# First additions of six images formed by TensorE in PSUM, and four residuals read back, at the end of a transformer block kernel

## The chip, the cores and the metric

One core of one Trainium2 chip. The metric is the device time of one execution in microseconds, the median of several runs; a profiled execution of the same program gives the trace.

## What is computed

Sixteen images of 256 x 256 pass through three stages with residual additions: a three-level Haar transform with learned band weights, causal attention with 16 heads, and a recurrent gated layer whose "time" runs over the images.

```python
h = tok(x, ...)
h = h + attn(layernorm(h), Wq, Wk, Wv, Wo)
h = h + ffn(layernorm(h), wf, uf, bf, wi, ui, bi, wc, uc, bc, wo, uo, bo, in_c)
...
c_final, _ = lax.scan(step, c0, x)      # x is [16 images, 256 rows, 256], c is [256 rows, 256]
h = tanh(einsum('tbi,oi->tbo', x, wo) + c_final @ uo.T + bo)
```

So the last line can start only when the state `c_final` has passed all sixteen images. For every image it needs two additions around a tanh: the product `x @ wo.T` of the image plus `c_final @ uo.T + bo`, the same for all images, and after the tanh the residual `h` of the image.

## The kernel before

The sixteen images run through the program in slots, several in flight, and a hand-written order for each engine (tables such as `PE_LAST`, one name per step, with the slot behind the point) says what TensorE, ScalarE, VectorE, GpSimd and SyncE do next. Each image is held as 128 partitions x 512 floats (two tiles of 128 rows by 256 columns), 256 KB. Each engine works through its own list strictly in order; a `wait_ge` holds back everything behind it on that engine.

The change concerns what follows the tables. After the step `X.17` TensorE has formed the sixteen products `x @ wo.T`; ScalarE has copied each from PSUM into the SBUF tensor `xo` (L787). The state's last gates come from the step `G.17`, just before `X.17`; ScalarE evaluates them (L782) and VectorE forms the last state `c2` (L897, L900, semaphore `c_ready`).

Then, in order:

- TensorE multiplies `c2` by `w_all[UX]` (`by_token(1, ...)`, L1191, recorded on L1020) into bank 1 of the PSUM tensor `stage`.
- VectorE adds the bias row and writes `cu` into SBUF (L967, semaphore `cu_ready`; `cu` is the tensor `xn`).
- For each image in `LAST_ORDER` VectorE adds `cu` to `xo` (L985, `pre_ready`), ScalarE takes the tanh in place (L819, `tanh_ready`). So both the first additions and the second ones below are on VectorE.
- Six images, 0 to 5 (`ACCUMULATED = 6`), need no second addition on VectorE: their residuals were written to `out` in the middle of the program (L631), and GpSimd issues a copy that adds `xo` onto `out` in memory (L709, `accum_op=ALU.add`).
- For the other ten VectorE adds the residual (`add_kept`, L981, `summed`) and SyncE stores the sum (L647). The residuals of images 8 to 15 lie in `hidden`; those of images 6 and 7 are read back from `out` into `tok_t` (L643, `reloaded`), once `tok_t` is free.

`LAST_ORDER` is 0, 8, 1, 9, 2, 10, 3, 11, 4, 12, 5, 13, 14, 15, 6, 7; VectorE makes the second addition of an image two places after the first addition in this order:

```python
for n, k in enumerate(LAST_ORDER):
    at = slice(k * IMG, (k + 1) * IMG)
    dve.tensor_tensor(xo[:, at], xo[:, at], flat_cu, ALU.add).then_inc(pre_ready, 1)
    if n >= 2:
        add_kept(n - 2)
```

The PSUM tensors are `stage` (three banks of 128 x 512 floats), `s1` (two, for the row maxima of the scores), `s2` (two, for the scores) and `pv` (one).

Of the kernel before, what the change touches and what calls it, by code (L numbers as in the profile page):

```python
# [22 lines left out]
ALU = mybir.AluOpType  # L23
ACT = mybir.ActivationFunctionType
# [3 lines left out]
IMAGES = 16  # L28
# [6 lines left out]
IMG = TILES * D  # L35
# [28 lines left out]
SPLIT = WQ, WK, WV, WF, WI, WC, WX, UF, UI, UC = range(10)  # L64
WHOLE = WO, UX = range(2)
RING = 8
ACCUMULATED = 6
LAST_ORDER = (0, 8, 1, 9, 2, 10, 3, 11, 4, 12, 5, 13, 14, 15, 6, 7)
ADDED_ORDER = [image for image in LAST_ORDER if image >= ACCUMULATED]

S1_BANKS = 12
S1_RING = 2
S2_BANKS = 12
# [42 lines left out]
    K3.15 MT.15 Q3.15 KP_2.15 CHI.14 V.15 E_0.15 E_1.15 E_2.15 E_3.15 E_4.15 E_5.15 E_6.15 LN2.15 E_7.15  # L116
    E_8.15 HALF_0.15 E_9.15 XT2.15 E_10.15 E_11.15 F.15 MT.16 HALF_1.15 E_0.16 E_1.16 E_2.16 I.15 E_3.16
    G.15 E_4.16 E_5.16 CHI.15 E_6.16 E_7.16 E_8.16 HALF_0.16 E_9.16 LN2.16 E_10.16 E_11.16 X.15 XT2.16
    HALF_1.16 F.16 I.16 LN2.17 G.16 XT2.17 CHI.16 X.16 F.17 I.17 G.17 CHI.17 X.17""".split()
DVE_FIRST = """XT1.0 STATS1.0 DOTS_0.0 DOTS_1.0 DOTS_2.0 DOTS_3.0 DOTS_4.0 USC.1 SHIFT1.0 LOGITS.0 M_0.0 M_1.0 XT1.1 M_2.0  # L120
    M_3.0 SOFTMAX.0 M_4.0 M_5.0 M_6.0 M_7.0 M_8.0 M_9.0 M_10.0 M_11.0 NEG.1 M_0.1 M_1.1 M_2.1 M_3.1 M_4.1
    M_5.1 M_6.1 M_7.1 STATS1.1 M_8.1 M_9.1 HALF_0.1 SHIFT1.1 M_10.1 M_11.1 NEG.2 XT1.2 HALF_1.1 NORM.1
# [6 lines left out]
    M_10.14 M_11.14 NEG.15 C_1.14 WO.15 CLO.14 STATS2.15 M_0.15 M_1.15 SHIFT2.15 M_2.15 M_3.15 M_4.15 M_5.15  # L129
    M_6.15 M_7.15 M_8.15 M_9.15 XT2.15 M_10.15 M_11.15 NEG.16 HALF_0.15 C_0.15 HALF_1.15 NORM.15 C_1.15  # L130
    WO.16 STATS2.16 SHIFT2.16 CLO.15 HALF_0.16 XT2.16 HALF_1.16 NORM.16 C_0.16 WO.17 STATS2.17 SHIFT2.17
    C_1.16 XT2.17 CLO.16 C_0.17 C_1.17 CLO.17""".split()
POOL_FIRST = """FWD_0.0 FWD_1.0 FWD_2.0 FWD_3.0 FWD_4.0 FWD_5.0 FWD_6.0 FWD_7.0 FWD_8.0 FWD_9.0 FWD_10.0 FWD_11.0 RSTD1.0
    BWD_0.1 BWD_1.1 BWD_2.1 BWD_3.1 BWD_4.1 BWD_5.1 BWD_6.1 BWD_7.1 SPLIT_3.0 SPLIT_4.0 BWD_8.1 BWD_9.1
    BWD_10.1 BWD_11.1 BWD_12.1 BWD_13.1 BWD_14.1 BWD_15.1 MASK_0.1 MASK_1.1 MASK_2.1 MASK_3.1 MASK_4.1
# [55 lines left out]
def job_number(bank, of_slot=None, of_job=None):  # L191

    n = 1 if bank == JOB_BANK["SUM"] else 0
    for job, t in program("PE"):
        if job in JOB_BANK and JOB_BANK[job] == bank:
            if (t, job) == (of_slot, of_job):
                return n
            n += runs(t, job)
    return n
# [41 lines left out]
def build(nc, x, weights, tok_w, tok_b, col_b, bo, halves, out):  # L241
    ctx = ExitStack()
    with ctx:
# [6 lines left out]
        def sem(name):  # L250
            return ctx.enter_context(nc.semaphore(name))
# [3 lines left out]
        xo = sb("xo", [P, IMAGES * IMG])  # L255
# [34 lines left out]
        tok_x = sb("tok_x", [P, XW])  # L290
        tok_t = sb("tok_t", [P, XW])
# [14 lines left out]
        cu = xn  # L306
        ident = sb("ident", [P, P])
# [10 lines left out]
        stage = ps("stage", [P, 3, 512])  # L318
        s1 = ps("s1", [P, S1_RING, 512])
        s2 = ps("s2", [P, 2, 512])  # L320
        pv = ps("pv", [P, 2, S])
# [27 lines left out]
        hidden_in = [sem("hidden_in_even"), sem("hidden_in_odd")]  # L349
        stage_full = [sem("stage_full0"), sem("stage_full1"), sem("stage_full2")]  # L350
        stage_emptied = [sem("stage_emptied0"), sem("stage_emptied1"), sem("stage_emptied2")]
# [6 lines left out]
        s1_full, s1_emptied = sem("s1_full"), sem("s1_emptied")  # L358
        s2_full, probs_ready = sem("s2_full"), sem("probs_ready")
        probs_masked = sem("probs_masked")  # L360
        max_part1, max_parts_ready = sem("max_part1"), sem("max_parts_ready")
        pv_done, inv_ready, attn_ready = sem("pv_done"), sem("inv_ready"), sem("attn_ready")
# [7 lines left out]
        c_ready = sem("c_ready")  # L370
        cu_ready = sem("cu_ready")
        pre_ready, tanh_ready, summed = sem("pre_ready"), sem("tanh_ready"), sem("summed")
        reloaded = sem("reloaded")
        stored, accumulated = sem("stored"), sem("accumulated")

        block = ctx.enter_context(nc.Block())
# [180 lines left out]
        def move_hidden(sp, first_image, of_pair=range(2), tiles=range(TILES)):  # L557

            blocks = P // BR
            for i in of_pair:  # L560
                for tile in tiles:
                    off = (first_image % RING + i) * IMG + tile * D
                    for ch in range(2):
# [2 lines left out]
                                     tok_x[first:first + 2 * blocks - 1:2, :].rearrange("b (r c) -> b r c", c=BC))\  # L566
                          .then_inc(hidden_in[i], 16)

        def kept(image):

            if image < RING:
                return tok_t[:, (image - ACCUMULATED) * IMG:(image - ACCUMULATED + 1) * IMG]
            return hidden[:, (image - RING) * IMG:(image - RING + 1) * IMG]

        HIDDEN_DMAS = TILES * 2 * 16
# [11 lines left out]
        @block.sync  # L587
        def _(sp):
            sp.dma_start(tok_x[:, :], x[0]).then_inc(tok_in, 16)
            sp.dma_start(tok_weights[:, :], tok_w).then_inc(tokw_in, 16)  # L590
            sp.dma_start(logit_b[:, 0:1], tok_b[0:1].partition_broadcast(P)).then_inc(small_in, 16)
            sp.dma_start(logit_b[:, 3:LOGITS], tok_b[1:10].partition_broadcast(P)).then_inc(small_in, 16)
            sp.dma_start(half_col[:, :, :], col_b).then_inc(small_in, 16)
            sp.dma_start(side[:, :], halves).then_inc(small_in, 16)
            sp.dma_start(bo_row[:, :], bo.partition_broadcast(P)).then_inc(small_in, 16)
            sp.dma_start(w_raw[:, WQ:WF], weights[:, WQ:WF]).then_inc(qkv_in, 16)
            sp.dma_start(w_raw[:, WF:], weights[:, WF:len(SPLIT)]).then_inc(ffn_in, 16)
            sp.dma_start(w_all[:, :, :, :], weights[:, len(SPLIT):]).then_inc(rest_in, 16)
            sp.wait_ge(tok_step, TOK_STEPS)
            for i in range(2):  # L600
                move_hidden(sp, 0, [i], [0])
            for i in range(2):
                sp.wait_ge(hidden_in[i], HIDDEN_DMAS)
            sp.dma_start(tok_x[:, :], x[1]).then_inc(tok_in, 16)

            for name, n, slot in steps("SP"):
                if name == "PIX" and slot.pair and slot.par == 0 and slot.t > 0:

                    for i in range(2):
                        wait(sp, hidden_in[i], slot, lambda t: HIDDEN_DMAS * (t // 2 + 1))  # L610
                    sp.dma_start(tok_x[:, :], x[slot.t // 2 + 1]).then_inc(tok_in, 16)
                if name == "MT" and slot.middle:
                    wait(sp, mt_emptied, slot, lambda t: t)
                    sp.dma_start(q_stack[QK_ROWS:S2_ROWS, 1 - slot.par].rearrange("r h t -> r (h t)"),
                                 max_rows[:, :]).then_inc(max_stacked, 16)
                if name == "P" and slot.front:

                    part = n

                    if part < 2:  # L620
                        wait(sp, (q1_ready, q2_ready)[part], slot, lambda t: t + 1)
                    else:
                        emptied(sp, slot, "Q")
                    stack_part(sp, slot, q_stacked, q_parts, q_stack, Q_BLOCKS, part)
                    if part == 0:
                        wait(sp, k1_ready, slot, lambda t: t + 1)
                        stack_part(sp, slot, k_stacked, k_parts, k_stack, K_BLOCKS, part)
                if name == "SPILL" and slot.back and slot.t - 2 < RING:

                    emptied(sp, slot, "WO")  # L630
                    sp.dma_start(rows_of(slot.at(lambda t: t - 2)),  # L631
                                 residual(slot, 2).rearrange("p (i c) -> p i c", i=TILES)).then_inc(spilled, 16)
                if name == "PAIR" and slot.pair and slot.par == 1:
                    if slot.t + 1 >= RING:
                        wait(sp, spilled, slot, lambda t: 16 * spills_before(t))
                    tok_wait(sp, slot, TOK_STEPS)
                    move_hidden(sp, slot.at(lambda t: t + 1))


            sp.wait_ge(tok_step, TOK_STEPS * IMAGES // 2)  # L640
            sp.wait_ge(spilled, 16 * RING)
            for k in range(ACCUMULATED, RING):
                sp.dma_start(kept(k).rearrange("p (i c) -> p i c", i=TILES), rows_of(k)).then_inc(reloaded, 16)  # L643

            for n, k in enumerate(ADDED_ORDER):
                sp.wait_ge(summed, n + 1)
                sp.dma_start(rows_of(k), xo[:, k * IMG:(k + 1) * IMG].rearrange("p (i c) -> p i c", i=TILES))\  # L647
                  .then_inc(stored, 16)
            sp.wait_ge(stored, 16 * (IMAGES - ACCUMULATED))
            sp.wait_ge(accumulated, 16 * ACCUMULATED)  # L650

# [62 lines left out]
        def _(act):  # L714
# [100 lines left out]

            for n, k in enumerate(LAST_ORDER):
                at = slice(k * IMG, (k + 1) * IMG)
                act.wait_ge(pre_ready, n + 1)
                act.activation(xo[:, at], xo[:, at], ACT.Tanh).then_inc(tanh_ready, 1)  # L819


        @block.vector
        def _(dve):
# [158 lines left out]

            for n, k in enumerate(LAST_ORDER):
                at = slice(k * IMG, (k + 1) * IMG)
                dve.tensor_tensor(xo[:, at], xo[:, at], flat_cu, ALU.add).then_inc(pre_ready, 1)  # L985
                if n >= 2:
                    add_kept(n - 2)
            add_kept(IMAGES - 2)
# [4 lines left out]
        def _(pe):  # L993
# [49 lines left out]
            def by_token(b, terms):  # L1043

                for i in range(TILES):
                    last = product(stage[:, b, i * D:(i + 1) * D], terms(slice(i * P, (i + 1) * P)))
                last.then_inc(stage_full[b], 1)

            def whole_terms(xt, w):
                return lambda toks: [(xt[:, k, toks], w_all[:, w, k, :]) for k in range(KT)]  # L1050
# [135 lines left out]

            pe.wait_ge(stage_emptied[1], job_number(1))
            pe.wait_ge(c_ready, IMAGES + 1)  # L1190
            by_token(1, whole_terms(c2, UX))  # L1191


def _lay_out(inputs):
# [47 lines left out]
```

## Time and profile before

| | |
|---|---|
| median of 3 runs (lowest to highest) | 575.21 us (574.52 to 576.44) |
| profiled execution, its own time | 574.07 us |
| its span, first to last instruction | 572.3 us |
| mean granted TensorE clock | 0.962 of full speed |
| busy share: TensorE / VectorE / ScalarE / GpSimd | 84% / 76% / 55% / 50% |

In the rows further down a line is that of the kernel before (L1020 is a helper of all products), PE is TensorE's matmul, PEld its weight load, DVE VectorE, ACT ScalarE, POOL GpSimd, SP SyncE. A `q` behind an engine's name means its queue of issues. A busy time is that of recorded instructions; matmuls overlap one another, so the distance between two starts is less than the duration of one.

### The profile page before, as it was taken

The numbers are of one execution on the slowest core, as the hardware profiler recorded it, in microseconds if no ns is written. First come the engines' busy times: TensorE is split into PE (matmuls) and PEld (weight loads), VectorE is DVE, ScalarE is ACT, GpSimd is POOL, SyncE is SP. The second block draws the span as 40 slices with busy tenths as digits, with TensorE's granted clock in tenths as the row PEclk, the third lists the DMA queues.
The fourth block names the chain that finished last, engine by engine and source line by source line (L and its number), as shares of the span: only waits on it lengthen the run. The fifth ranks groups of instructions, "written<-read, shape, count | busy, mean of one in ns | idle before, by whom it ended". The sixth has DMA issues, their size and how long they took to land.

```text
span 572.3 us, 12408 instructions
## 1 busy us (share of the span) xinstructions
PE 480.6 (84%) x4457; PEld 400.7 (70%) x4472; DVE 435.2 (76%) x1582; ACT 314.0 (55%) x659; POOL 288.4 (50%) x484
## 2 busy tenths in 40 slices
PE   0068887999999999999999999998999998998840
PEld 0046666778787878787778878787878887677830
DVE  6757679777988798878887887879887778756266
ACT  0432366465747566565647465746565664654343
POOL 7355677855475636572675447464652230422022
PEclk9997699999999999999999989999999999999885
DMA  7442422060406250533126140614060404010029
GB/s 281 162 116 79 103 61 59 24 181 2 132 2 146 61 131 2 116 89 89 44 53 153 32 100 1 150 38 113 1 135 17 112 1 113 1 40 1 1 38 256
DMA packets 46989, 46.28 MB, mean 81 GB/s; under 512 B 5328, under 2 KB 45392, under 8 KB 46672
## 3 DMA queue, kind: packets, MB, share of 16 engines
q1 hardware_dynamic: 37808, 37.37, 24.0%
q10 hardware_dynamic: 7488, 6.56, 4.6%
q0 software_dynamic: 1632, 1.57, 1.8%
q8 instruction: 35, 0.57, 0.4%
q14 instruction: 26, 0.21, 0.1%
HBM read 9.56 MB, written 6.29 MB: 28 GB/s over the span
## 4 chain that ended last, share of the span: by engine, by line
PE 58%; DVE 20%; ACT 6%; issue 5%; POOL 5%; DMA 3%; SPq 2%; ACTq 0%; DVEq 0%
PE stage L1020 36%; PE s L1120 6%; PE pv L1165 6%; PE s L1146 4%; PE s L1117 3%; PE stage L1014 2%; POOL ln L536 2%; DVE row_max L927 2%; ACT xn L549 2%; SPq L581 2%; DVE xo L985 2%; DVE hidden L881 2%; DVE row_sum L953 1%; DMA tok_x<-x_in 1%; DVE bn L523 1%
## 5 line engine op out<-in xcount | busy, mean ns | idle before, releaser
L698 POOL TENSOR_SCALAR_AFFINE_SELECT probs<-probs 128x256 f32<-128x256 f32 (+1 forms) x192 | 100.1, 530 | 137.1 <-ACT probs L812 134.3
L812 ACT ACTIVATE probs<-s 128x512 f32<-128x512 f32 x192 | 107.6, 599 | 24.4 <-PE s L1146 22.6
L927 DVE TENSOR_REDUCE row_max<-s 128x2 f32<-128x512 f32 x128 | 83.9, 685 | 36.4 <-PE s L1120 36.3
L1020 PE MATMUL stage<-xt_hi,w_hi 128*128 128x256 f32 x320 | 98.8, 309 | 5.3 <-DVE c_lo L861 2.2
L1020 PE MATMUL stage<-xt_hi,w_lo 128*128 128x256 f32 x320 | 91.9, 287 | 0.0
L1020 PE MATMUL stage<-xt_lo,w_hi 128*128 128x256 f32 x320 | 91.7, 287 | 0.0
L782 ACT ACTIVATE gate<-stage,gate_b 128x256 f32<-128x256 f32 x96 | 40.3, 471 | 80.4 <-PE stage L1020 80.4
L1120 PE MATMUL s<-k_stack,q_stack 96*128 96x256 bf16 (+1 forms) x512 | 75.2, 254 | 6.1 <-DMA k_stack<-k_parts 2.3
L935 DVE CUSTOM_DVE_ANT_0 s<-s,mask_qk 128x128 f32<-128x128 f32 x256 | 65.6, 321 | 7.3 <-issue 7.2
L1020 PEld LDWEIGHTS stage<-xt_hi,w_hi 128*128 128x128 f32 x320 | 63.0, 197 | 10.0 <-issue 6.7
L1146 PE MATMUL s<-q_stack,k_stack 98*128 98x256 bf16 (+1 forms) x512 | 66.3, 251 | 3.0 <-ACT probs L812 1.5
L1020 PEld LDWEIGHTS stage<-xt_hi,w_lo 128*128 128x128 f32 x320 | 62.9, 197 | 0.3
L1020 PEld LDWEIGHTS stage<-xt_lo,w_hi 128*128 128x128 f32 x320 | 62.6, 195 | 0.0
L1165 PE MATMUL pv<-probs,v_pad 128*32 128x256 f32 (+1 forms) x1024 | 55.4, 335 | 2.9 <-POOL probs L698 2.9
L1120 PEld LDWEIGHTS s<-k_stack,q_stack 96*128 96x128 bf16 x512 | 43.3, 101 | 17.2 <-DMA q_stack<-q_parts 7.1
L1020 PE MATMUL stage<-c_hi,w_hi 128*128 128x256 f32 x192 | 54.6, 284 | 0.0
L1020 PE MATMUL stage<-c_hi,w_lo 128*128 128x256 f32 x192 | 54.5, 284 | 0.0
L1020 PE MATMUL stage<-c_lo,w_hi 128*128 128x256 f32 x192 | 54.4, 283 | 0.0
L1146 PEld LDWEIGHTS s<-q_stack,k_stack 98*128 98x128 bf16 x512 | 37.8, 100 | 14.9 <-ACT probs L812 4.3
L549 ACT ACTIVATE xn<-hidden,ln 128x256 f32<-128x256 f32 x64 | 34.9, 594 | 18.4 <-DVE ln L541 18.1
L1165 PEld LDWEIGHTS pv<-probs,v_pad 128*32 128x32 f32 x1024 | 27.2, 110 | 25.2 <-issue 8.3
L1020 PE MATMUL stage<-w_hi,xt_hi 128*128 128x256 f32 x128 | 39.6, 309 | 0.1
(130 smaller groups left out, 1152.8 us busy)
## 6 DMA issues: line engine op xcount, KB each, us to landing
q_stack<-q_parts SPq DMA_DIRECT2D x96, 128.0 KB, 3.2
k_stack<-k_parts SPq DMA_DIRECT2D x48, 128.0 KB, 3.2
k_stack<-k_parts ACTq DMA_DIRECT2D x48, 128.0 KB, 3.2
tok_x<-x_in SPq DMA_DIRECT2D x8, 512.0 KB, 3.3
hidden<-tok_x SPq DMA_DIRECT2D x60, 64.0 KB, 2.1
out<-xo SPq DMA_DIRECT2D x10, 256.0 KB, 4.8
out<-hidden SPq DMA_DIRECT2D x8, 256.0 KB, 2.7
xo<-weights_in SPq DMA_DIRECT2D x1, 1792.0 KB, 13.5
```

The costliest lines, as they stand in the source:

```text
L536: eng.tensor_tensor(ln[:, 1, :], ln[:, 0, :], neg_half[:, :], ALU.pow).then_inc(rstd_done[which], 1)
L549: last = eng.activation(xn[:, i, :], src[:, i, :], ACT.Identity, scale=ln[:, 1, i:i + 1], bias=ln[:, 2, i:i + 1])
L698: pool.affine_select(out=own_keys, in_=own_keys, compare_op=ALU.is_ge, fill=0.0, base=0, pattern=[[0, heads], [1, P]], channel_multiplier= ...
L782: last = act.activation(gate[:, g, m, :], bank(name)[:, m * S:(m + 1) * S], ACT.Tanh, scale=0.5 if name in "FI" else 1.0, bias=gate_b[:, g ...
L812: act.activation(probs[:, n % PROB_RING, :], s2[:, n % 2, :], ACT.Exp, scale=SCALE)\
L927: dve.tensor_reduce(row_max[:, 1, 2 * n - 8:2 * n - 6], s1[:, n % S1_RING, :].rearrange("p (h k) -> p h k", h=2), AX_X, ALU.max)\
L935: last = dve.tensor_tensor_reduce(at, at, mask_qk[:, :], 1.0, LOWEST, ALU.add, ALU.max, row_max[:, 0, 4 * n + m:4 * n + m + 1])
L1020: last = pe.matmul(dst, lhs, rhs, start=(clear and n == 0), stop=(n == len(terms) - 1), skip_group_check=not clear)
L1117: pe.matmul(by_head[:, :, P:S], ident_b[:, :], mask_qk[:, :].unsqueeze(1).to_broadcast([P, 2, P]), start=True, stop=False, skip_group_chec ...
L1120: last = pe.matmul(by_head[:, m, :], q_stack[0:QK_ROWS, slot.par, h, i * P:(i + 1) * P], k_stack[0:QK_ROWS, slot.par, h, 0:keys], start=(i ...
L1146: last = pe.matmul(by_head[:, m, :], k_stack[0:S2_ROWS, par, place(h), i * P:(i + 1) * P], q_stack[0:S2_ROWS, par, place(h), S - queries:S ...
L1165: last = pe.matmul(pv[32 * j:32 * (j + 1), which, S - queries:S], lhs, probs[:, b, m * queries:(m + 1) * queries], start=(which == 0 and i ...
```

## The change

TensorE takes over the first addition of images 0 to 5 (`BY_TENSOR = 6`). It multiplies the identity by `xo` of such an image into a PSUM bank that is free by then (`take_product`: two banks of `s1`, two of `s2`, `pv`, and bank 0 of `stage` for image 5), later multiplies the identity by `cu` into the same bank without clearing it, and ScalarE takes the tanh straight from PSUM. Five of the six products stand between `X.17` and the product of the last state, the sixth behind it. The number of images that end by accumulating copies falls from six to four; the residuals of images 4 and 5 are read back as well, so that four are read back, two into `tok_t` and two into `tok_x`. Two step names leave the tables.

```diff
-ACCUMULATED = 6
+ACCUMULATED = 4
+BY_TENSOR = 6
 LAST_ORDER = (0, 8, 1, 9, 2, 10, 3, 11, 4, 12, 5, 13, 14, 15, 6, 7)
+BY_VECTOR = [image for image in LAST_ORDER if image >= BY_TENSOR]
...
-    HALF_1.16 F.16 I.16 LN2.17 G.16 XT2.17 CHI.16 X.16 F.17 I.17 G.17 CHI.17 X.17""".split()
+    HALF_1.16 F.16 I.16 LN2.17 G.16 XT2.17 CHI.16 X.16 F.17 I.17 G.17 X.17""".split()
...
-    C_1.16 XT2.17 CLO.16 C_0.17 C_1.17 CLO.17""".split()
+    C_1.16 XT2.17 CLO.16 C_0.17 C_1.17""".split()
...
+        def sum_bank(image):
+
+            return (s1[:, 0], s1[:, 1], s2[:, 0], s2[:, 1], pv[:, :, :].rearrange("p a t -> p (a t)"), stage[:, 0])[image]
+
         def kept(image):
 
             if image < RING:
-                return tok_t[:, (image - ACCUMULATED) * IMG:(image - ACCUMULATED + 1) * IMG]
+                half = image % 2
+                return (tok_t, tok_x)[(image - ACCUMULATED) // 2][:, half * IMG:(half + 1) * IMG]
...
             sp.wait_ge(tok_step, TOK_STEPS * IMAGES // 2)
+            for i in range(2):
+                sp.wait_ge(hidden_in[i], HIDDEN_DMAS * IMAGES // 2)
             sp.wait_ge(spilled, 16 * RING)
             for k in range(ACCUMULATED, RING):
                 sp.dma_start(kept(k).rearrange("p (i c) -> p i c", i=TILES), rows_of(k)).then_inc(reloaded, 16)
...
             for n, k in enumerate(LAST_ORDER):
                 at = slice(k * IMG, (k + 1) * IMG)
-                act.wait_ge(pre_ready, n + 1)
-                act.activation(xo[:, at], xo[:, at], ACT.Tanh).then_inc(tanh_ready, 1)
+                if k < BY_TENSOR:
+                    act.wait_ge(tensor_sum_ready, k + 1)
+                    act.activation(xo[:, at], sum_bank(k), ACT.Tanh).then_inc(tanh_ready, 1)
+                else:
+                    act.wait_ge(pre_ready, BY_VECTOR.index(k) + 1)
+                    act.activation(xo[:, at], xo[:, at], ACT.Tanh).then_inc(tanh_ready, 1)
...
             for n, k in enumerate(LAST_ORDER):
                 at = slice(k * IMG, (k + 1) * IMG)
-                dve.tensor_tensor(xo[:, at], xo[:, at], flat_cu, ALU.add).then_inc(pre_ready, 1)
+                if k >= BY_TENSOR:
+                    dve.tensor_tensor(xo[:, at], xo[:, at], flat_cu, ALU.add).then_inc(pre_ready, 1)
                 if n >= 2:
                     add_kept(n - 2)
...
+            pe.wait_ge(s1_emptied, S1_BANKS * IMAGES)
+            pe.wait_ge(probs_ready, S2_BANKS * IMAGES)
+            pe.wait_ge(attn_ready, 2 * IMAGES)
+
+            def take_product(k):
+                pe.matmul(sum_bank(k), ident[:, :], xo[:, k * IMG:(k + 1) * IMG], start=True, stop=True)
+
+            for k in range(BY_TENSOR - 1):
+                take_product(k)
             pe.wait_ge(stage_emptied[1], job_number(1))
             pe.wait_ge(c_ready, IMAGES + 1)
             by_token(1, whole_terms(c2, UX))
+            pe.wait_ge(stage_emptied[0], job_number(0))
+            take_product(BY_TENSOR - 1)
+            pe.wait_ge(cu_ready, 1)
+            for k in range(BY_TENSOR):
+                pe.matmul(sum_bank(k), ident[:, :], cu[:, :, :].rearrange("p i c -> p (i c)"), start=False, stop=True,
+                          skip_group_check=True).then_inc(tensor_sum_ready, 1)
```

TensorE's list from the last records of `X.17` to its end, before (`w_all,c` is the product of the last state):

```order
L1020 MATMUL stage<-w_hi,xt_hi 128x256
L1020 MATMUL stage<-w_hi,xt_lo 128x256
L1020 MATMUL stage<-w_lo,xt_hi 128x256
L1020 MATMUL stage<-w_all,c 128x256 x4
L243 UNCONDITIONAL_BRANCH
```

and now (`xo,ident` is `take_product`, `xn,ident` adds `cu`):

```order
L1034 MATMUL stage<-w_lo,xt_hi 128x256
L1208 MATMUL s<-xo,ident 128x512 x4
L1208 MATMUL pv<-xo,ident 128x512
L1034 MATMUL stage<-w_all,c 128x256 x4
L1208 MATMUL stage<-xo,ident 128x512
L1219 MATMUL s<-xn,ident 128x512 x4
L1219 MATMUL pv<-xn,ident 128x512
L1219 MATMUL stage<-xn,ident 128x512
L245 UNCONDITIONAL_BRANCH
```

Five products on `xo` now stand between `X.17` and the product of the last state.

VectorE's list from the last state on, before (`xn` is written as `cu`; `xo<-xo,xn` is a first addition, `xo<-xo,hidden` a second):

```order
L900 SCALAR_TENSOR_TENSOR c<-gate 128x512
L967 TENSOR_TENSOR xn<-stage,bo_row 128x512
L985 TENSOR_TENSOR xo<-xo,xn 128x512 x4
L981 TENSOR_TENSOR xo<-xo,hidden 128x512
L985 TENSOR_TENSOR xo<-xo,xn 128x512 x2
L981 TENSOR_TENSOR xo<-xo,hidden 128x512
```

and now:

```order
L913 SCALAR_TENSOR_TENSOR c<-gate 128x512
L980 TENSOR_TENSOR xn<-stage,bo_row 128x512
L999 TENSOR_TENSOR xo<-xo,xn 128x512 x2
L994 TENSOR_TENSOR xo<-xo,hidden 128x512
L999 TENSOR_TENSOR xo<-xo,xn 128x512
L994 TENSOR_TENSOR xo<-xo,hidden 128x512
```

The first additions of images 0 to 5 are gone, so that the second addition of image 8 follows two first additions (images 8 and 9) and no longer four.

## Rows read from the trace of the kernel before

**Rows 1.** The page: span, then DMA busy tenths and rate in 40 slices.

```profile
span 572.3 us, 12408 instructions
...
DMA  7442422060406250533126140614060404010029
...
GB/s 281 162 116 79 103 61 59 24 181 2 132 2 146 61 131 2 116 89 89 44 53 153 32 100 1 150 38 113 1 135 17 112 1 113 1 40 1 1 38 256
```

**Rows 2.** Stretches: length, busy us (instructions) per engine, TensorE clock, DMA share, GB/s.

```profile
core 0: us, PE busy (x) PEld busy (x) DVE busy (x) ACT busy (x) POOL busy (x), PEclk, DMA share, GB/s
547.40:548.66 1.26, 0.16 (x2) 0.03 (x1) 1.08 (x2) 0.59 (x1) 0.00 (x0) 1.00 0.00 0
548.66:550.70 2.04, 1.97 (x8) 1.41 (x8) 0.03 (x1) 0.00 (x0) 0.00 (x0) 1.00 0.00 0
550.70:555.20 4.50, 0.00 (x0) 0.00 (x0) 4.47 (x8) 2.51 (x5) 1.79 (x2) 0.73 0.01 2
555.20:563.00 7.80, 0.00 (x0) 0.00 (x0) 7.80 (x14) 5.51 (x10) 5.63 (x5) 0.50 1.15 221
563.00:567.70 4.70, 0.00 (x0) 0.00 (x0) 4.13 (x7) 1.84 (x3) 0.00 (x0) 0.50 1.19 249
567.70:571.10 3.40, 0.00 (x0) 0.00 (x0) 0.00 (x0) 0.00 (x0) 0.00 (x0) 0.50 1.09 371
```

**Rows 3.** Timeline of the end: start us, us, engine line, what, [idle before <-releaser].

```profile
547.28 0.28 PE L1020 MATMUL stage<-w_lo,xt_hi 128*128 128x256 f32 x1
...
547.83 0.69 DVE L900 SCALAR_TENSOR_TENSOR c<-gate 128x512 f32<-128x512 f32 x1
...
548.66 1.97 PE L1020 MATMUL stage<-w_all,c 128*128 128x256 f32 x8 [1.11 <-DVE c L900]
...
550.67 0.69 DVE L967 TENSOR_TENSOR xn<-stage,bo_row 128x512 f32<-128x512 f32 x1 [2.15 <-PE stage L1020]
...
551.39 2.50 DVE L985 TENSOR_TENSOR xo<-xo,xn 128x512 f32<-128x512 f32 x4
...
552.12 2.44 ACT L819 ACTIVATE xo<-xo 128x512 f32<-128x512 f32 x4 [3.94 <-DVE xo L985]
...
553.41 3.85 POOL L709 DMA_DIRECT2D out<-xo  x3 [22.73 <-ACT xo L819]
...
554.52 14.15 SPq L647 DMA_DIRECT2D out<-xo  x10
...
565.85 1.28 DVE L981 TENSOR_TENSOR xo<-xo,tok_t 128x512 f32<-128x512 f32 x2
```

**Rows 4.** TensorE by line and shape, whole program: busy us, mean ns of one.

```profile
L1120 PE MATMUL s<-k_stack,q_stack 96*128 96x256 bf16 x256 | 49.2, 276 | 0.0
...
L1165 PE MATMUL pv<-probs,v_pad 128*32 128x256 f32 x512 | 41.4, 395 | 2.9 <-POOL probs L698 2.9
...
L1165 PE MATMUL pv<-probs,v_pad 128*32 128x128 f32 x512 | 26.1, 275 | 0.0
...
L1003 PE MATMUL stage<-k_parts,minus_ident_b 128*128 128x512 bf16 x32 | 12.3, 385 | 3.9 <-ACT k_parts L743 3.1 <-ACT k_parts L752 0.8
```

**Rows 5.** Groups by line and shape, 546 to 573 us.

```profile
L985 DVE TENSOR_TENSOR xo<-xo,xn 128x512 f32<-128x512 f32 x16 | 10.3, 681 | 0.0
...
L819 ACT ACTIVATE xo<-xo 128x512 f32<-128x512 f32 x16 | 9.9, 630 | 7.9 <-DVE xo L985 7.9
```

**Rows 6.** The residual reloads' line: ns min/median/max, first and last start us.

```profile
L643 SPq DMA_DIRECT2D tok_t<-out x2: 373/512/651, 501.9 to 502.3; - x2
```

**Rows 7.** DMA queues, 555 to 568 us: packets, MB, share of 16 engines.

```profile
q0 software_dynamic: 1616, 1.56, 79.0%
...
q1 hardware_dynamic: 1469, 1.42, 35.3%
```

**Rows 8.** Two stretches around an earlier pause of TensorE, columns as in rows 2.

```profile
533.00:535.70 2.70, 0.61 (x6) 0.38 (x4) 2.58 (x4) 1.69 (x3) 0.00 (x0) 1.00 0.00 0
535.70:538.90 3.20, 3.12 (x14) 3.15 (x15) 0.00 (x0) 0.00 (x0) 0.00 (x0) 0.50 0.00 0
```

More of the change, by code:

```diff
@@ L372, in build @@
         pre_ready, tanh_ready, summed = sem("pre_ready"), sem("tanh_ready"), sem("summed")
-        reloaded = sem("reloaded")
+        reloaded, tensor_sum_ready = sem("reloaded"), sem("tensor_sum_ready")
         stored, accumulated = sem("stored"), sem("accumulated")
```

## Prediction

> **What bounds the kernel now.** I read the page's DMA rows first, because the program ends with stores: the span is 572.3 us, and in the last of the 40 slices the DMA engines are busy as nowhere in the ten slices before it [rows 1]. Then the end in stretches [rows 2]. From 555.20 to 571.10 us the DMA share is never below 1.09: the engines have transfers of several queues open all the time. VectorE is busy without a gap up to 567, but stores go on for 4 us after it, at 371 GB/s from 567.70 to 571.10. That is 3.40 us x 371 GB/s = 1.26 MB, nearly five images of 0.262 MB, waiting when VectorE has made its last sum. So the end is set by the DMA engines: by the moment at which they get their first copy, and by the work that the sixteen copies make. The chain of waits ends on VectorE's additions; it follows semaphores and doesn't see that backlog.
>
> What comes ahead of the first copy is the timeline's to show [rows 3]. TensorE starts its last record of `X.17` at 547.28 and is then idle; `c2` is finished at 547.83 + 0.69 = 548.52; the state's product runs from 548.66 for 1.97; `cu` from 550.67; the first addition from 551.39; the first tanh from 552.12; GpSimd issues the first accumulating copy at 553.41. Each of these hangs on the one before it. Behind them VectorE makes 16 first and 10 second additions, a first one with 0.681 us on record and no idle time before it [rows 5], the last ending at 565.85 + 1.28 = 567.13: (567.13 - 551.39) / 26 = 0.605 us each.
>
> **The change, term by term.** *Five products in TensorE's idle time.* They stand before the state's product, and TensorE takes its list in order, so they cost what doesn't fit between `X.17` and `c2`. Price: the state's product is 4 matmuls in the code and 8 records in the trace [rows 3], so one 128x512 f32 matmul is two records. The 8 records take 1.97 us; with 0.395 for one, as another f32 product of 256 columns has it [rows 4], starts are (1.97 - 0.395) / 7 = 0.225 us apart, for 256 columns. Going from 128 to 256 columns makes an f32 record 395 - 275 = 120 ns longer; going from 256 to 512 columns makes a bf16 record 385 - 276 = 109 ns longer, half as much per column [rows 4]. So 256 columns more are 0.22 to 0.24 us in f32; I take 0.218, twice the bf16 step, since that step reaches up to 512 columns. That makes 0.44 us per record, **0.88 us per product**. Lower bound: a record of 512 columns as close as one of 256, 0.45 us per product. Upper bound: records that don't overlap, 0.395 + 0.218 = 0.61, so 1.2 us. The value taken is the one that follows from two kinds of record at the clock of this stretch, 1.00 in rows 2.
>
> `X.17`'s records of 256 columns in split weights are busy 0.28 and not 0.39; I put the first free start at 547.40. No row shows three semaphore waits that are already satisfied; I allow 0.1 us, between 0 and 0.14 (548.66 - 548.52, a wait that had to be served). Five products end at 547.5 + 4.4 = 551.9. The state's product moves from 548.66 to 551.9: **+3.24 us**. Only 548.66 - 547.4 = 1.26 us of the 4.4 are covered by TensorE's idle time. (Bounds: 547.4 + 2.25 = 549.65, +1.0; 547.54 + 6.1, +5.0.)
>
> *The sixth product* runs while VectorE writes `cu` (0.72 us from 550.67 to 551.39): it is issued about 0.15 us before that product's last record drains, so it is over when `cu` is. Nothing, at most 0.2.
>
> *The first tanh.* Before, it starts 552.12 - 551.36 = 0.76 us after `cu`. Now a matmul on `cu` stands there: 0.14 to serve the wait, 0.44 to the second record, 0.60 until that has ended, 0.03 to ScalarE: 1.21 us. **+0.45 us** (lower bound 0, with short records; upper 0.7).
>
> *The rest of the additions.* TensorE then delivers an image each 0.88 us; ScalarE needs one each two tanhs, 2 x 2.44 / 4 = 1.22 [rows 3], so TensorE stays ahead. ScalarE has the reserve: it waited 7.9 us for VectorE before [rows 5]. VectorE has 10 first and 12 second additions left, 22 x 0.605 = 13.3 instead of 15.7. But the second addition of image 8 follows two first additions now and waits for the second tanh: two additions end 1.2 after `cu`, the second tanh ends 1.21 + 1.24 = 2.45 after it. That gives back 1.2 of the 2.4 us. The last sum comes 3.24 - 1.2 = +2.0 us later, while a backlog remains; it doesn't decide.
>
> *Two accumulating copies become plain stores.* A plain image costs 0.262 MB / 371 GB/s = 0.71 us of the DMA engines [rows 2]. From 555 to 568 us the plain queue moved 1.42 MB, worth 1.42 / 0.371 = 3.83 us; the engines were full for 12.8 us, so 8.97 us are left for the 1.56 MB of the accumulating queue [rows 7], 5.95 images: 1.51 us each. The two together give 6 x 1.51 + 10 x 0.71 = 16.2 us against the 15.9 of rows 2. Two images fewer at the higher price: 2 x (1.51 - 0.71) = **-1.60 us**. Bounds: 0, if the accumulation was not what slowed the engines; -2.0, if the whole packet time counts, 79.0% of 13 us / 5.95 = 1.73 per image [rows 7]. The sums of images 8 and 9 also follow each other a little faster than before, worth 0 to -0.3; I take 0.
>
> *The reloads* of images 4 and 5 go out behind those at 501.9 and 502.3 us [rows 6], fifty us before their use, with SyncE's other work issued. Nothing; without that cover 2 x 0.71. SyncE's two new waits are for moves that ended long before. The two step names that leave the tables made no instruction: slot 17 fails the test `slot.t + 1 < SLOTS`.
>
> **Sum:** +3.24 + 0.45 - 1.60 = **+2.1 us**. The profiled execution took 574.07 us, its span 572.3; it would take 576.2. The median shown is 575.21, 1.1 above that execution, so I expect 577.3. No change means within 0.3%, 1.7 us, about what a measurement of this kernel can tell.
>
> **Rivals.** *A: long records stream closer.* If a record of 512 columns costs no more than one of 256 (the lower bound), the state's product moves by 1.1, the first tanh by 0, the copies give back 1.6: -0.5, 574.7, no change. For each product price p the total is about 6p - 3.2, so it is not slower by 0.3% below p = 0.82, and level at 0.53; to be faster by 0.3% p would have to be 0.25, under the lower bound. For it: no f32 record of 512 columns is in the trace. Against it: both steps of rows 4 grow with the columns. The Trainium skill (TensorE: Matmul & The Clock Gate, Back-to-back issue gap) gives about 81 ns per matmul for 128 columns and 131 for 512 in a sustained stream, less than in proportion; scaled by that, p would be an estimated 0.6 and the total +0.4. No run here shows it. Chance 0.14.
>
> *B: the accumulating copies don't matter.* If each image costs the DMA engines the same, nothing is given back: +3.7, 578.9. For it: each copy moves 256 KB. The Trainium skill (DMA: Bandwidth & Descriptors, Issuing engines are not separate DMA queues) says that transfers from all issuers share the same engines and that another issuer saves only issue time. Against it: the rate rises from 221 to 371 GB/s as the accumulating copies run out [rows 2]. Chance 0.10.
>
> *C: a slower clock under the copies.* After an earlier pause TensorE ran for 3.2 us at a granted clock of 0.50, 1.2 GHz [rows 8]. If its wait for `cu` did that, the matmuls on `cu` would take 1.76 each, ScalarE would wait for them, and the later accumulating copies would come about 1 us later: +3.1, 578.3. Against it: TensorE now works from `X.17` to its end with waits of a few tenths. Chance 0.07.
>
> *D: the end doesn't follow the DMA engines as I think*, and denser stores give more back: between -2 and 0. Chance 0.07.
>
> **Chances and range.** Forecast 0.62; its own error of about 0.5 us leaves a quarter of that within 0.3% (2.1 against 1.7). Slower: 0.46 + 0.10 + 0.07 = 0.63. Same: 0.16 + 0.14 + 0.03 = 0.33. Faster: 0.04, from D. The range goes from 575.3, which leaves out most of A and D, to 578.9, which takes in C and B.
>
> **What would show it.** In the changed profile: ten records on `xo` between `X.17` and the state's product, with starts 0.44 apart; that product starting near 551.9; first tanh 1.2 us after `cu`; VectorE idle about 1.2 us before the second addition of image 8; the DMA engines full from about 559 to 573. The forecast is wrong if the records lie 0.25 apart or less, if the state's product starts before 550.5, or if the DMA engines have pauses before the last store.

## The result

The changed kernel took 579.82 us in the median of 12 runs, against 574.87 for the kernel before: ratio 1.0062, 95% interval [1.0039, 1.0085], or +3.6 us. Two further comparisons of the same kernel gave 1.0015 [0.9991, 1.0038] and 1.0054 [1.0032, 1.0075]. Two of the three intervals leave out no change; taken together the changed kernel is slower, by about 2.5 us in the mean of the three. The forecast was +2.1. The two medians lie 4.95 us apart, more than the ratio says: seven of the changed kernel's twelve runs took 579.5 to 580.6 us, the other five 574.8 to 577.8, and the median falls among the seven.

The profiled execution took 580.12 us, its span is 578.4, 6.1 us more than in [rows 1]. Its timeline at the end, the lines that answer to [rows 3] (start us, us, engine line, what, idle before):

```profile
551.25 0.28 PE L1034 MATMUL stage<-w_lo,xt_hi 128*128 128x256 f32 x1
...
551.37 3.59 PE L1208 MATMUL s<-xo,ident 128*128 128x512 f32 x8
...
551.80 0.69 DVE L913 SCALAR_TENSOR_TENSOR c<-gate 128x512 f32<-128x512 f32 x1
...
554.80 1.02 PE L1208 MATMUL pv<-xo,ident 128*128 128x512 f32 x2
...
555.66 1.89 PE L1034 MATMUL stage<-w_all,c 128*128 128x256 f32 x8
...
557.58 0.69 DVE L980 TENSOR_TENSOR xn<-stage,bo_row 128x512 f32<-128x512 f32 x1 [5.10 <-PE stage L1034]
...
558.31 1.29 DVE L999 TENSOR_TENSOR xo<-xo,xn 128x512 f32<-128x512 f32 x2
...
558.33 3.70 PE L1219 MATMUL s<-xn,ident 128*128 128x512 f32 x8
...
559.49 0.60 ACT L829 ACTIVATE xo<-s 128x512 f32<-128x512 f32 x1 [7.34 <-PE s L1219]
...
560.64 0.69 DVE L994 TENSOR_TENSOR xo<-xo,hidden 128x512 f32<-128x512 f32 x1 [1.04 <-ACT xo L832]
...
560.75 5.11 POOL L718 DMA_DIRECT2D out<-xo  x4 [24.63 <-ACT xo L832]
...
561.36 11.85 SPq L656 DMA_DIRECT2D out<-xo  x10
...
571.48 1.28 DVE L994 TENSOR_TENSOR xo<-xo,tok_x 128x512 f32<-128x512 f32 x2
```

Here `X.17` begins its last record at 551.25, not 547.28: 3.97 us are lost before the change is reached. From that record on, the changed program does what it was forecast to do. The last state is finished at 551.80 + 0.69 = 552.49, 1.24 us behind the record, exactly as before. But TensorE has begun its five products at 551.37 and is through with them at 555.66, where the state's product starts, 3.0 us later than the 0.14 us behind the state that it had before. The first tanh starts 559.49 - 558.27 = 1.22 us after `cu`, before 0.76. VectorE waits 1.04 us for it before the second addition of image 8.

I call **tail** the time from the start of the last record of `X.17` to the end of the span. Before it was 572.3 - 547.28 = 25.0 us, now 578.4 - 551.25 = 27.15: **+2.1 us**, the forecast. The other 4.0 us lie ahead of it.

The same end in stretches, for [rows 2] (length, busy us per engine, TensorE clock, DMA share, GB/s):

```profile
551.37:555.66 4.29, 4.29 (x13) 1.90 (x12) 1.08 (x2) 0.58 (x1) 0.00 (x0) 1.00 0.01 4
561.50:562.50 1.00, 1.00 (x4) 0.51 (x3) 1.00 (x3) 1.00 (x3) 1.00 (x3) 1.00 0.21 75
562.50:570.00 7.50, 1.25 (x3) 0.19 (x1) 7.50 (x14) 4.93 (x10) 3.37 (x3) 0.82 1.13 219
570.00:572.50 2.50, 0.00 (x0) 0.00 (x0) 2.50 (x5) 1.05 (x2) 0.00 (x0) 0.50 1.17 266
572.50:577.30 4.80, 0.00 (x0) 0.00 (x0) 0.27 (x1) 0.00 (x0) 0.00 (x0) 0.50 1.06 374
```

TensorE keeps its full clock through the products. The DMA engines are full from 562.5 to 577.3 and move 374 GB/s after VectorE's last sum at 572.76: the copies still set the end.

The price of the products, for [rows 4] (busy us, mean ns of one):

```profile
L1208 PE MATMUL s<-xo,ident 128*128 128x512 f32 x8 | 3.6, 592 | 0.0
...
L1034 PE MATMUL stage<-w_all,c 128*128 128x256 f32 x8 | 1.9, 379 | 0.0
```

A record of 512 columns takes 592 ns, one of 256 takes 379: 213 ns more. Ten records fill 555.66 - 551.37 = 4.29 us: 0.43 apart, 0.86 us per product.

### The profile page after: what moved, and what is told of

It reads as the page before. It is cut to its first block, busy times and chain, and to the rows that moved or that the text cites. A ratio compares the mean times of both kernels' runs of the same rounds, so it can differ in the third digit from the quotient of the medians.

```text
span 578.4 us, 12471 instructions
## 1 busy us (share of the span) xinstructions
PE 495.7 (86%) x4496; PEld 406.4 (70%) x4496; DVE 432.6 (75%) x1578; ACT 313.2 (54%) x659; POOL 284.9 (49%) x482
## 4 chain that ended last, share of the span: by engine, by line
PE 60%; DVE 16%; ACT 5%; issue 4%; POOL 4%; SPq 4%; DMA 4%; DVEq 0%; ACTq 0%
PE stage L1034 36%; PE s L1134 6%; PE pv L1179 6%; PE s L1160 4%; SPq L588 3%; PE s L1131 3%; PE stage L1028 2%; DMA q_stack<-q_parts 2%; DVE row_max L940 2%; POOL ln L538 2%; ACT xn L551 2%; DVE hidden L894 1%; DMA tok_x<-x_in 1%; DVE xo L994 1%; PE stage L1017 1%
## 5 line engine op out<-in xcount | busy, mean ns | idle before, releaser
L1134 PE MATMUL s<-k_stack,q_stack 96*128 96x256 bf16 (+1 forms) x512 | 76.4, 257 | 8.3 <-DMA q_stack<-q_parts 3.7
L1160 PE MATMUL s<-q_stack,k_stack 98*128 98x256 bf16 (+1 forms) x512 | 67.7, 255 | 3.1 <-ACT probs L821 1.5
L1179 PE MATMUL pv<-probs,v_pad 128*32 128x256 f32 (+1 forms) x1024 | 57.0, 342 | 2.7 <-POOL probs L707 2.7
```

Source lines behind the costliest of these rows:

```text
L1134: last = pe.matmul(by_head[:, m, :], q_stack[0:QK_ROWS, slot.par, h, i * P:(i + 1) * P], k_stack[0:QK_ROWS, slot.par, h, 0:keys], start=(i ...
L1160: last = pe.matmul(by_head[:, m, :], k_stack[0:S2_ROWS, par, place(h), i * P:(i + 1) * P], q_stack[0:S2_ROWS, par, place(h), S - queries:S ...
L1179: last = pe.matmul(pv[32 * j:32 * (j + 1), which, S - queries:S], lhs, probs[:, b, m * queries:(m + 1) * queries], start=(which == 0 and i ...
```

## The experiments

Nine comparisons, the first being the result, of twelve runs each, six of e4 and five of e6. Each line gives the ratio to the kernel before, timed on the same chip in the same comparison, and from the run's own trace the start of the last record of `X.17` and the tail.

| run | ratio, 95% interval | `X.17` at, us | tail, us |
|---|---|---|---|
| before | | 547.28 | 25.02 |
| changed | 1.0062 [1.0039, 1.0085] | 551.25 | 27.15 |
| e1, changed again | 1.0015 [0.9991, 1.0038] | 549.31 | 26.89 |
| e7, changed a third time | 1.0054 [1.0032, 1.0075] | 551.19 | 27.21 |
| e2, idle products | 0.9996 [0.9976, 1.0016] | 551.04 | 24.96 |
| e8, clock kept | 0.9991 [0.9965, 1.0016] | 550.63 | 24.97 |
| e4, six copies | 1.0075 [1.0054, 1.0096] | 547.05 | 28.95 |
| e5, four copies alone | 0.9982 [0.9962, 1.0001] | 547.59 | 24.01 |
| e3, products spread | 0.9978 [0.9956, 1.0001] | 548.82 | 24.18 |
| e6, spread, two copies | 0.9926 [0.9903, 0.9950] | 544.82 | 22.68 |

The tail is the same within 0.3 us wherever the program of the tail is the same; the place of `X.17` moves over 6 us, and late and early ones are found among the old programs and among the new. Each line's trace is one execution.

### Where do the four microseconds ahead of the tail come from?

**e1 and e7** are the changed kernel, unchanged.

> The changed kernel once more, unchanged. The tail (from the start of the last record of X.17 to the end of the span) was 25.0 us before and 27.15 us after the change; the profiled run lost another 4.0 us ahead of it. Theory C (the part ahead of the tail varies from run to run, and the change has no hand in it): the tail is again 27.1 us within 0.3, and the median lands near +2 us. Theory P (the changed program is slower ahead of the tail as well): median +3 to +4 us, and the tail's start again 2 us or more later than before.

> The changed kernel a third time, since its medians were +4.9 and +1.2 us against before while its tail was 2.1 and 1.9 us longer. Theory C (ahead of the tail every run loses 1.55 us in some slots where TensorE waits and its clock falls, by chance): tail 27.0 us, median between +1 and +4, pooled near +2. Theory P: median again above +3.5.

Measured: tails of 26.89 and 27.21 us, ratios 1.0015 and 1.0054, medians +1.2 and +2.1 us. The tail repeats, the rest doesn't. But in e1 `X.17` came 2.0 us late again, one of the two signs that I had asked of Theory P, and two of the three ratios stand for more than +3 us. So a kernel is needed that has the old program ahead of the tail.

**e2** adds twelve matmuls behind the state's product of the kernel before; nobody reads their sums.

```diff
             by_token(1, whole_terms(c2, UX))
...
+            for k in range(6):
+                pe.matmul(banks[k], ident[:, :], w_all[:, UX].rearrange("p k c -> p (k c)"), start=True, stop=True)
+            pe.wait_ge(cu_ready, 1)
+            for k in range(6):
+                pe.matmul(banks[k], ident[:, :], cu[:, :, :].rearrange("p i c -> p (i c)"), start=False, stop=True,
+                          skip_group_check=True)
```

> The kernel before, with twelve matmuls of the new shape added to TensorE behind the state's product; nothing reads their sums, and no other engine's list changes. Tests whether more TensorE instructions at the end change what goes before. Theory C: same time as before (within 1 us), tail 25.0 us. Theory P, if the longer TensorE program is the cause: +1.5 to +4 us, all of it ahead of the tail.

Measured: ratio 0.9996, tail 24.96, and still `X.17` at 551.04 in its profiled run, as late as in the changed kernel. Its program up to there is that of the kernel before, which had 547.28. So a profiled run can be 3.8 us late ahead of the tail without the change; and matmuls in the tail that nobody waits for cost nothing.

**e8** puts two such matmuls behind `XT2.17` of the kernel before, where TensorE waits for `c_lo`.

```diff
                 elif slot.has(name):
                     job_matmuls(slot, name)
+                    if name == "XT2" and slot.t == SLOTS - 1:
+                        pe.wait_ge(s1_emptied, S1_BANKS * IMAGES)
+                        for k in range(2):
+                            pe.matmul(s1[:, k], ident[:, :], w_all[:, UX].rearrange("p k c -> p (k c)"), start=True,
+                                      stop=True)
```

> The kernel before with two matmuls on weights behind XT2.17 whose sums nobody reads, in the 2.15 us that TensorE waits for c_lo; only that. In the profile of before F.17 then ran 14 of its records at half the clock, and from one X copy to the next took 12.77 us; it was 11.3 us where the clock stayed. Theory: F.17 always at full clock, last slot 11.3 us, median 0 to 1.5 us below before (by how often before loses it); tail 25.0 us unchanged.

Measured: ratio 0.9991, tail 24.97, last slot 11.31 us. That is what the theory said, and it isn't shown by it. The half clock of [rows 8] comes back in e2, which has the same program up to there: its last slot took 12.81 us, for 12.77. But the last slot took 11.3 us also in the changed kernel's three profiles, in e4 and in e5, which wait for `c_lo` as long (2.14 to 2.16 us, the kernel before and e2 2.17 and 2.16) and have nothing behind `XT2.17`. The first records of F.17 in e2 and in the changed kernel (columns as above):

```profile
539.40:542.60 3.20, 3.09 (x15) 3.12 (x16) 0.00 (x0) 0.00 (x0) 0.00 (x0) 0.52 0.00 0
...
541.20:544.40 3.20, 3.18 (x26) 3.20 (x27) 0.00 (x0) 0.03 (x1) 0.00 (x0) 1.00 0.00 0
```

Two of two profiles with the old program have the half clock there, and none of the five with the same wait and the new one, which differs ahead of the tail by SyncE's waits and at most two reloads. Whether that is chance or the change's doing is not shown; if it is the change's, it is a gain of 1.5 us and not the loss that is looked for.

The profile of e8 shows, too, what the late runs lose. TensorE's clock in one slot of e8 (columns as above):

```profile
155.00:157.00 2.00, 1.52 (x17) 1.33 (x18) 1.90 (x12) 1.52 (x4) 1.90 (x4) 1.00 0.00 1
157.00:159.00 2.00, 2.00 (x23) 0.94 (x21) 2.00 (x14) 1.58 (x5) 0.81 (x2) 0.54 0.00 0
159.00:161.00 2.00, 2.00 (x18) 1.88 (x17) 1.69 (x14) 1.15 (x3) 0.89 (x2) 0.61 0.04 8
161.00:163.00 2.00, 2.00 (x19) 2.00 (x19) 1.53 (x7) 0.17 (x1) 0.00 (x0) 1.00 0.00 0
```

and in the same slot of the kernel before:

```profile
152.40:154.40 2.00, 1.25 (x14) 1.03 (x14) 1.42 (x10) 1.01 (x3) 2.00 (x4) 1.00 0.03 10
154.40:156.40 2.00, 1.78 (x28) 1.27 (x29) 2.00 (x16) 2.00 (x6) 1.23 (x3) 1.00 0.00 0
156.40:158.40 2.00, 2.00 (x23) 1.98 (x21) 1.96 (x15) 1.40 (x4) 0.63 (x2) 1.00 0.03 8
158.40:160.40 2.00, 2.00 (x20) 1.93 (x19) 1.61 (x9) 0.41 (x2) 0.26 (x1) 1.00 0.00 0
```

In e8 TensorE has just paused for 0.88 and 0.48 us, and the granted clock is 0.54 and 0.61 for four microseconds (1.2 GHz for most of them); the slot, from one copy of `X` to the next, takes 32.34 us; in the kernel before TensorE pauses for 0.47 and 0.89 us at the same places, keeps 1.00, and the slot takes 30.80. Of the slots of this kind the kernel before, e1, e3 and e5 had one at 32.4 us, e2 and e4 two, the changed kernel, e7 and e8 three each, e6 none. Each costs 1.55 us; the first copy of `X`, too, comes anywhere from 105.99 to 109.81 us. Together they make most of the spread of the third column. Each run's mean granted clock was kept too, and the runs without a trace point the same way. Of the 29 runs of the kernel before beside e7, the four at 0.965 took 573.6 to 573.9 us, the three at 0.957 575.9 to 577.9, the one at 0.947 579.9; of the changed kernel's twelve runs in the result, the seven slowest are the seven at 0.964 and below. Why the clock falls behind the same pauses in one execution and not in another stays open; no run shows that the change has a hand in the late slots, and e2 and e8 show that they need none.

### What do the parts of the change cost?

**e4** takes back the smaller number of accumulating copies and leaves TensorE's part.

```diff
-ACCUMULATED = 4
+ACCUMULATED = 6
```

> The changed kernel with six accumulating copies again and two reloads; TensorE's part stays. Theory 'copies priced 1.51 and 0.71 us': 1.6 us longer than the changed kernel, tail 28.7 us. Rival (the accumulating copies don't matter to the DMA engines): tail 27.15 us as in the changed kernel.

Measured: tail 28.95, ratio 1.0075. The three profiles of the changed kernel have 27.1 in the mean, so two images are worth 1.87 us; the rival, that the kind of copy doesn't matter, falls. (The two kinds also differ in who issues them, GpSimd or SyncE; no run separates that from the accumulating.) Against the kernel before, which has as many copies of each kind, e4 loses 3.9 us: 2.95 up to `cu`, 0.46 up to the first tanh, and 0.5 that I had not in the sum. In the traces' packets this 0.5 is a difference of two: the first packet comes 2.77 us after the first tanh and not 3.24, which gives back 0.47, but from the first packet to the last it is 17.15 us and not 16.21 (16.10 and 16.18 in e2 and e8), 0.94 more for the same copies. The order of the copies differs most one microsecond after their start. In the changed kernel:

```profile
DMA packets 83, 0.08 MB, mean 85 GB/s; under 512 B 0, under 2 KB 83, under 8 KB 83
...
q0 software_dynamic: 83, 0.08, 105.7%
```

and in the kernel before, at the same distance from its start:

```profile
DMA packets 230, 0.24 MB, mean 236 GB/s; under 512 B 0, under 2 KB 230, under 8 KB 230
...
q0 software_dynamic: 114, 0.12, 72.7%
...
q1 hardware_dynamic: 116, 0.12, 43.5%
```

(packets, MB, share of 16 engines). Now the first store comes early, is done, and the accumulating copies are alone: 85 GB/s. Before, they had a store beside them there: 236 GB/s. That microsecond is not the loss by itself, for the early store had moved 0.26 MB in the one before it. The first six microseconds, in the kernel before and then in e4:

```profile
q0 software_dynamic: 759, 0.74, 85.3%
q1 hardware_dynamic: 550, 0.53, 31.2%
...
q0 software_dynamic: 574, 0.56, 72.8%
q1 hardware_dynamic: 737, 0.72, 37.9%
```

Both have moved 1.3 MB, but e4 has 0.18 MB more of accumulating copies left, the dearer kind: an estimated 0.18 / 0.262 x 0.94 = 0.65 us, most of the 0.94. So the denser order, which I put at 0 to -0.3, seems to have cost 0.5 us. That is what is left over of one trace; no run changes the order alone, and this cause is argued, not shown.

**e5** is the other half of the change: four accumulating copies, and all first additions on VectorE.

```diff
-BY_TENSOR = 6
+BY_TENSOR = 0
...
-            for k in range(BY_TENSOR - 1):
-                take_product(k)
...
-            take_product(BY_TENSOR - 1)
-            pe.wait_ge(cu_ready, 1)
...
```

> Only the half of the change that has nothing to do with TensorE: four accumulating copies and four reloads, all first additions on VectorE (28 additions there). Theory (both the DMA work and VectorE's last sum bound the end): the state's product starts as before; the copies give back 1.8 us (28.95 - 27.0 in the runs with six and four copies), but VectorE's last sum comes at 28 x 0.605 = 16.9 us after cu instead of 15.8, and the last store needs about 3 us and the end 1 us behind it: 20.9 us from cu to the end as before, tail 25.0 us, at best 24. Rival (DMA work alone): tail 23.2 us.

Measured: tail 24.01, 1.0 less than before, at the good end of what I allowed, since the last store and the end took 2.95 us and not 4; in time 0.9982 [0.9962, 1.0001], not clear of no change. Its last sums (timeline):

```profile
566.27 2.78 SPq L656 DMA_DIRECT2D out<-xo  x4
...
567.36 1.29 DVE L994 TENSOR_TENSOR xo<-xo,tok_x 128x512 f32<-128x512 f32 x2
```

The last sum ends at 568.65 and the span at 571.6, 2.95 us later; in the kernel before it is 5.2 us. The DMA share falls to 0.73 between 567.7 and 568.7 us, before the last stores. So here VectorE's last sum bounds the end, not the DMA engines' work alone, for which I expected a tail of 23.2: the reason why the copies alone give 1.0 and not 1.8.

**e3** keeps both halves and moves TensorE's products into idle time.

```diff
                 elif slot.has(name):
                     job_matmuls(slot, name)
...
+                    if name == "XT2" and slot.t == SLOTS - 1:
...
+                        take_product(0)
+                        take_product(1)
...
+            take_product(2)
             pe.wait_ge(stage_emptied[1], job_number(1))
             pe.wait_ge(c_ready, IMAGES + 1)
             by_token(1, whole_terms(c2, UX))
+            take_product(3)
+            pe.wait_ge(cu_ready, 1)
+            for k in range(4):
+                add_state(k)
+            take_product(4)
+            add_state(4)
             pe.wait_ge(stage_emptied[0], job_number(0))
-            take_product(BY_TENSOR - 1)
-            pe.wait_ge(cu_ready, 1)
-            for k in range(BY_TENSOR):
...
+            take_product(5)
+            add_state(5)
```

> The changed kernel with the five early products spread over idle time of TensorE: two behind XT2.17, where it waits 2.15 us for c_lo, one behind X.17 (0.86 us into a gap of 1.26), one while cu is formed, two between the additions of cu. Theory 'blocked list' (the five products held back the state's product by 3.0 us): the state's product starts 0.14 us after c2 again, the tail is 27.15 - 3.0 = 24.1 us, 0.9 less than before; and F.17 may keep the full clock, which is worth up to 1.3 us more before the tail. Rival (the end hangs on the DMA work alone): tail 27 us.

(`add_state(k)` is the matmul on `cu` for image k.) Measured: tail 24.18, ratio 0.9978 [0.9956, 1.0001]. The timeline of its end:

```profile
548.82 0.28 PE L1034 MATMUL stage<-w_lo,xt_hi 128*128 128x256 f32 x1
...
548.94 1.02 PE L1186 MATMUL s<-xo,ident 128*128 128x512 f32 x2
...
549.37 0.69 DVE L913 SCALAR_TENSOR_TENSOR c<-gate 128x512 f32<-128x512 f32 x1
...
550.21 1.97 PE L1034 MATMUL stage<-w_all,c 128*128 128x256 f32 x8 [0.25 <-DVE c L913]
...
552.01 1.02 PE L1186 MATMUL s<-xo,ident 128*128 128x512 f32 x2
...
552.21 0.69 DVE L980 TENSOR_TENSOR xn<-stage,bo_row 128x512 f32<-128x512 f32 x1 [2.15 <-PE stage L1034]
...
552.96 0.30 PEld L1213 LDWEIGHTS s<-xn,ident 128*128 128x128 f32 x2 [0.75 <-DVE xn L980]
```

One product of 0.86 us lies in the gap behind `X.17`, and the state's product starts 550.21 - 550.06 = 0.15 us after the state, as before the change. That is the 3.0 us, shown: the same products, at another place in TensorE's list, cost nothing. The last slot took 11.3 us, as in the changed kernel, so the clock of F.17 gave nothing on top.

**e6** is e3 with two accumulating copies; a third pair of residuals is read back into `tok_weights`.

```diff
-ACCUMULATED = 4
+ACCUMULATED = 2
...
-                return (tok_t, tok_x)[(image - ACCUMULATED) // 2][:, half * IMG:(half + 1) * IMG]
+                return (tok_t, tok_x, tok_weights)[(image - ACCUMULATED) // 2][:, half * IMG:(half + 1) * IMG]
```

> The kernel with spread products, with two accumulating copies and six reloads (the third pair of residuals in tok_weights). Theory: another 1.8 us of DMA work less, until VectorE's last sum (14.5 + 2 x 0.6 = 15.7 us after cu) plus 3.5 to 4 us for the last store and the end bounds it: 19.5 us from cu, tail 23.5 us, 1.5 less than before and 0.6 less than with four copies. If the DMA work alone counted: tail 22.4 us. If the copies had no more to give: 24.2.

Measured: tail 22.68, 2.3 less than before; median 570.66 against 575.28, ratio 0.9926 [0.9903, 0.9950]. This version beats both kernels, by the ratio to the kernel before. About 2 us of the 4.3 lie ahead of the tail. Its profile has no slot at 32.4 us and a last slot of 11.3, against one and 12.77 in the kernel before; that its program makes this likelier is not shown by five runs. The span ends 567.5 - 564.60 = 2.9 us after the last sum:

```profile
561.02 3.98 SPq L656 DMA_DIRECT2D out<-xo  x5
...
563.31 1.29 DVE L994 TENSOR_TENSOR xo<-xo,tok_weights 128x512 f32<-128x512 f32 x2
```

as in e5: between 563.9 and 564.9 us the DMA share falls to 0.83, the engines have no backlog any more, and VectorE's last sum is the bound now. It came 15.7 us after `cu`, as forecast; the tail is 0.8 shorter than the 23.5 I expected because the last store and the end took 2.9 us and not 3.5 to 4. By the length of the tail alone the rival's 22.4 lies as near.

## Why the prediction was right, and where it wasn't

- **The five products.** Forecast +3.24 us, measured 4.41 - 1.38 = +3.0, from the start of `X.17`'s last record to the state's product. Record spacing 0.43 for 0.44; the three waits I allowed 0.1 us for cost nothing (the first product starts 0.12 us behind the last record, the usual distance). e3 shows that this place in the list is the whole of it.
- **The sixth product** lies beside `cu`, as forecast: 557.38 to 558.40, and the first matmul on `cu` starts at 558.33.
- **The first tanh.** Forecast +0.45, measured 1.22 - 0.76 = +0.46.
- **The copies.** Forecast -1.60, measured -1.87 between e4 and the changed kernel; but what I put down to the order of the copies, and took as 0, came to +0.5. Together -1.35. This is the mis-sized term: I had prices from a mixture of both kinds and no row in which accumulating copies ran alone for long.
- **The sum.** 3.0 + 0.46 - 1.87 + 0.5 = 2.1, forecast 2.1. The 0.5 is what e4's tail left over, so that this sum closes by its making; and it agrees with the forecast to a tenth because the errors of the terms (-0.2, -0.3, +0.5) cancel, which is luck. Of the result's +3.6 us the other 1.5 lie ahead of the tail, by difference; in the mean of three comparisons it is 0.5. The forecast had no term for it. With it the result, 575.21 x 1.0062 = 578.8, came just under the upper end of the range, 578.9, and the changed kernel's own median, 579.82, lies above it.
- **Rival A**, long records closer together, falls: 0.43 us for 512 columns and 0.225 for 256. The estimate of 0.6 us per product, worked out for it from the figures of the Trainium skill (TensorE: Matmul & The Clock Gate, Back-to-back issue gap), is not borne out for f32 here: 0.86. **Rival B** falls with e4: an accumulating copy keeps the engines longer, by 0.94 us an image. The Trainium skill (DMA: Bandwidth & Descriptors, Issuing engines are not separate DMA queues) says that the engines are shared and that another issuer saves only issue time. With the first the trace agrees, 72.7% and 43.5% of the same 16 engines in one microsecond; the second did not carry over to a copy of another kind. **Rival C** falls: the granted clock is 1.00 up to 562.5. **Rival D** named the right place, the order of the stores, with the other sign.

## What to carry to other kernels

"Into the idle time of an engine" is a length and a place: five products of 0.86 us don't fit a gap of 1.26 us in front of an instruction that the end waits for, while they cost nothing with two in an earlier gap, one in this one and two behind the state's product. Price a copy by what the DMA engines did beside it, and look which of backlog and last sum bounds the end before adding relief to either. When a kernel's runs spread over more than the effect, measure the effect in the trace, from a landmark that the change doesn't touch.

## What was not expected of the hardware

- Accumulating copies had no single rate. Alone, early on, they moved 85 GB/s with all engines occupied (share 105.7%); both kinds together moved 236, plain stores alone 374. But in the kernel before, five microseconds after its start, they moved 190 GB/s almost alone (560.36 to 561.36 us, below). So the price of an image is better read from an exchange: 0.94 us more than a plain store, by e4.

```profile
q0 software_dynamic: 189, 0.19, 118.8%
q1 hardware_dynamic: 17, 0.01, 4.4%
```

- TensorE's granted clock fell to half behind pauses of under 1 us (0.88 and 0.48 in e8) in some profiles and not in others whose program is the same up to there, at 1.55 us per slot. The spread of the times (572.5 to 578.8 us over 29 runs of the kernel before in one comparison), which follows the mean clock, is larger than the change.
- SyncE's issue of a store took 0.37 to 0.97 us before (up to 1.10 in e2), and up to 1.6 us in the changed kernel and in e4. Their stores come closer together while the DMA engines are full, which fits but is not shown to be the cause:

```profile
L656 SPq DMA_DIRECT2D out<-xo x12: 372/732/1598, 561.4 to 574.1; - x12
```
